# State-space stage: all loads issued at once, transposed input and output, rotary tables scaled first, a carries' buffer for each pair

## The chip, the cores and the metric

The kernel runs on eight cores of one Trainium2 chip. Each core has TensorE (PE), VectorE (DVE), ScalarE (ACT), GpSimd (POOL), SyncE (SP, which here only issues transfers) and 16 DMA engines. The time is the device time of the slowest core, in microseconds; the median of three runs is quoted. Cores 0 to 3 work on the first sequence of the batch, 4 to 7 on the second. Until the last two stages the four cores of a sequence compute the same; then each takes a quarter of the tokens. They exchange nothing.

## The reference

Eight layers on x of (2, 1024, 128), each with a residual; the first is the state-space layer, the only one that the change touches inside:

```python
xz = x @ W_in;  x_inner, z = split(xz)                  # 256 channels each
xc = silu(causal_conv4(x_inner) + conv_b)
dt = softplus(xc @ W_dt + b_dt);  Bm = xc @ W_B;  Cm = xc @ W_C     # state of 64
state_t = exp(-dt_t) * state_{t-1} + (dt_t * xc_t) outer Bm_t
y_t = state_t . Cm_t + D * xc_t
out = (y * silu(z)) @ W_out
```

Then follow two local-attention layers with a feed-forward part (stage tf, called twice; rotary embedding of queries and keys from tables of cosine and sine), causal attentions (single, rope, multi) and clipped linear layers. Stages run in the order mamba, tf, single, tf, rope, linear, multi, linear_own. All is in float32, apart from some attention parts.

## The kernel before, in words

The activations lie transposed, features on partitions: xT is 128 x 1024. Each engine's program is written out by hand, with waits on semaphores; `need(eng, sem, n)` is a wait if n is over 0. Between stages stands a gate: each of the four compute engines drains (line 153), adds one to stage_done, and waits until all four did. SP waits on the same count and then issues the next stage's loads.

**Start.** SP issues ident, xin (x with tokens on partitions), identb, meanw, headw, centrew and own (lines 222 to 228), 768 KB in all. TensorE waits for all of them, transposes x in eight pieces (L241), VectorE copies them into xT (L248). GpSimd sets constants and then runs 49 drains, each of which adds one to a semaphore of a later stage (L259). Behind the gate SP issues m_w (774 KB), m_qmat (640 KB), m_gmask (512 KB) and m_bdt (128 KB) on one semaphore (L305), then both layers' weights wl (1606.5 KB each, L233) and the rotary table rot0 (2048 KB, L234).

**State-space stage (mamba).** Layer norm (L184, L187 on TensorE, L192 to L198 on ScalarE, L203 on VectorE), in two halves of 512 tokens. Each half is multiplied by W_in (L317, four matmuls, two passes each), copied into m_xi (L588) and convolved on VectorE (L577 and three fused operations L581 for each of four groups). Then a prologue over four pairs of 128-token chunks computes, overlapped by pair: transposed inputs (L329) and the products with W_dt, W_B, W_C (L337), m_uu (L633), softplus, m_dtt, m_dtx, decays to the chunk's end (L347) and their exponentials m_ea (L471, two a pair: k = 0 and 1), m_xe on GpSimd (L526), the masked products m_gm (L563, one chunk on VectorE, one on GpSimd), the chunk's state contribution (`states`, L356) and the carried state m_hst (`carry`, L622 and L626, two steps a pair). m_ea has two buffers; ScalarE waits ahead of its first for m_xe and ahead of its second for the carries of the pair before.

The loop has 4 pairs times 8 steps. Step k: decay(k + 2) on TensorE (L400) into bank 5 + k % 3, its exponential m_ev on ScalarE (L514), m_xv = m_ev * m_dtx on GpSimd (L546; not at a pair's first step), two 256-column matmuls (L441: with m_hst at a pair's first step, else with m_xv), the product m_tv on VectorE (L681) and its accumulation (L655 at a pair's first step, else L659). Decay(0) waits until all carries are done, as bank 5 holds the states. At a later pair's steps the y of the pair before is turned (L418), given its skip (L666) and gated on GpSimd (L536); at pair 2, step 6, the first half's output (L408, `output(0)`) is put between. In pair 2, steps 1 to 4, GpSimd scales two pieces of the rotary table each behind its m_xv (L556, eight pieces of 512 columns) for stage tf.

**End.** Behind the last gate TensorE transposes the core's 256 columns xq (L2099), VectorE copies them (L2104), SP stores them (L2109).

## Time and profile before

| | us |
|---|---|
| median of 3 runs | 1134.17 (1133.15 to 1135.43) |
| the profiled execution, device time | 1132.36 |
| its span, core 5, first to last instruction | 1130.6 |
| spans of the eight cores | 1119.5 to 1130.6 |
| state-space stage ends (core 5) | 165.7 |
| busy: TensorE, VectorE, ScalarE, GpSimd | 942.5, 609.8, 569.7, 124.6 |

All rows are of core 5, the slowest of the profiled execution. A row of the timeline gives start, duration, engine, line, operation, output and inputs; rows of one kind that follow each other are merged (x4), and in brackets stands how long the engine was idle before and what released it. A float32 matmul appears as two passes. The granted clock of TensorE is a share of full speed: 1.00 is 2.4 GHz, 0.50 is 1.2 GHz.

### The profile page before, as it was taken

To read this page: it belongs to the slowest core of one execution; us is meant where nothing else is said; L and a number is where in the kernel's file an instruction comes from. 1 tells how busy PE (TensorE), PEld (TensorE's weight loads), DVE (VectorE), ACT (ScalarE), POOL (GpSimd) and SP (SyncE) were. 2 spreads that over 40 slices of the span, in tenths; PEclk is the share of its full clock that TensorE was granted. 3 is DMA by queue.
4 is the path that set the end of the run, shared out by engine and by line. 5 is a ranking of instruction groups with operands and counts; after the bars stand their busy time and mean duration, and the time that the engine had idled before them with its cause. 6 is when DMAs were issued, how large, how long until landed. Compare 5 with 4: busy or idle time off the path is not lost. (4 is left out here: it accounts for less than half of the span.)

```text
span 1130.6 us, 14990 instructions; the slowest of 8 cores (1119.5 to 1130.6 us)
## 1 busy us (share of the span) xinstructions
PE 942.5 (83%) x5785; PEld 476.0 (42%) x5785; DVE 609.8 (54%) x901; ACT 569.7 (50%) x809; POOL 124.6 (11%) x101
## 2 busy tenths in 40 slices
PE   5569777698998677789889677999999985799996
PEld 2336443344444233344444333622222222588885
DVE  1668555566655232556656343888888605434341
ACT  2433116677775324666777321076766762345442
POOL 1136844000000400000000030000000005000000
PEclk9889878999999878899999988999999998799999
DMA  6200014232140001331332027400000002200000
GB/s 220 73 1 1 0 36 119 64 88 72 38 95 20 14 1 35 83 82 33 90 83 50 1 82 128 78 1 1 1 1 1 1 1 85 44 1 1 1 1 8
DMA packets 20889, 48.98 MB, mean 43 GB/s; under 512 B 5465, under 2 KB 12049, under 8 KB 19473
## 3 DMA queue, kind: packets, MB, share of 16 engines
q1 hardware_dynamic: 20818, 48.01, 17.5%
q8 instruction: 47, 0.77, 0.3%
q14 instruction: 24, 0.20, 0.1%
HBM read 21.46 MB, written 1.72 MB: 21 GB/s over the span
## 5 line engine op out<-in xcount | busy, mean ns | idle before, releaser
L2055 DVE TENSOR_REDUCE ra_mx<-ps 128x1 f32<-128x512 f32 x256 | 162.1, 685 | 47.7 <-PE ps L1898 47.7
L2000 ACT ACTIVATE ra_pt<-ps 128x1024 f32<-128x1024 f32 x128 | 123.7, 1022 | 42.9 <-PE ps L1915 42.8
L1898 PE MATMUL ps<-ra_ks,ra_qs 72*128 72x512 bf16 x256 | 90.6, 385 | 9.3 <-DMA ra_ks<-parts 8.4
L1143 DVE TENSOR_TENSOR ab<-ps,rot 128x1024 f32<-128x1024 f32 x32 | 39.2, 1225 | 79.3 <-ACT sq L1051 55.4
L1915 PE MATMUL ps<-ra_qs,ra_ks 73*128 73x512 bf16 x256 | 75.6, 380 | 4.7 <-ACT ra_pt L2000 4.5
L882 PE MATMUL ps<-hA,wl 128*128 128x512 f32 x128 | 64.4, 626 | 7.2 <-DVE nT L203 6.5
L1928 PE MATMUL ps<-ra_pt,ra_vc 128*32 128x512 f32 x512 | 68.2, 605 | 0.6 <-ACT ra_pt L2000 0.6
L1065 ACT ACTIVATE pt<-ps 128x1024 f32<-128x1024 f32 x32 | 32.8, 1024 | 52.1 <-PE ps L905 51.7
L1429 PE MATMUL ps<-cm_qm,cm_kk 128*128 128x32 f32 (+7 forms) x256 | 55.5, 327 | 4.0 <-DVE cm_bm L1658 4.0
L1542 ACT ACTIVATE cm_pt<-ps 128x64 f32<-128x64 f32 (+3 forms) x64 | 26.2, 409 | 62.7 <-PE ps L1437 62.6
L968 PE MATMUL ps<-xcf,wl 128*128 128x512 f32 x96 | 47.7, 639 | 7.0 <-DVE xcf L1190 5.7
L1898 PEld LDWEIGHTS ps<-ra_ks,ra_qs 72*128 72x128 bf16 x256 | 21.0, 97 | 72.3 <-DVE ra_mx L2055 36.0
L1453 PE MATMUL ps<-cm_pt,cm_vc 128*128 128x32 f32 (+7 forms) x256 | 50.5, 325 | 0.0
L892 PE MATMUL ps<-sq,headw 64*64 64x512 f32 x256 | 36.6, 643 | 16.4 <-ACT pt L1065 16.4
L1161 DVE SCALAR_TENSOR_TENSOR qk<-ps,ab 128x1024 f32<-128x1024 f32 x32 | 39.2, 1225 | 20.4 <-ACT ps L1060 17.8
L1151 DVE TENSOR_TENSOR ab<-xw,rot 128x1024 f32<-128x1024 f32 x32 | 39.1, 1223 | 19.3 <-DMA xw<-xs 19.2
L1046 ACT ACTIVATE xs<-ps 128x1024 f32<-128x1024 f32 x32 | 32.8, 1024 | 32.1 <-PE ps L882 32.1
L514 ACT ACTIVATE m_ev<-ps 128x512 f32<-128x512 f32 x32 | 19.1, 597 | 56.2 <-PE ps L400 56.2
L1429 PEld LDWEIGHTS ps<-cm_qm,cm_kk 128*128 128x128 f32 x256 | 42.3, 195 | 11.9 <-issue 8.0
L1870 PE MATMUL ps<-ra_wo,ident 128*128 128x256 f32 (+1 forms) x132 | 46.6, 461 | 0.0
L928 PEld LDWEIGHTS ps<-vs,pt 128*64 128x64 f32 x512 | 34.1, 144 | 27.0 <-issue 27.0
L192 ACT ACTIVATE lns<-ps 128x512 f32<-128x512 f32 (+1 forms) x15 | 8.7, 583 | 72.5 <-PE ps L184 72.5
(267 smaller groups left out, 1842.0 us busy)
## 6 DMA issues: line engine op xcount, KB each, us to landing
xw<-xs SPq DMA_DIRECT2D x128, 128.0 KB, 2.3
vs<-va SPq DMA_DIRECT2D x24, 260.0 KB, 3.2
rot<-in_rot SPq DMA_DIRECT2D x2, 2048.0 KB, 15.8
wl<-in_wl SPq DMA_DIRECT2D x2, 1606.5 KB, 15.7
ra_qs<-parts SPq DMA_DIRECT2D x12, 192.0 KB
vs<-va SPq DMA_DIRECT2D x12, 130.0 KB, 3.5
parts<-ra_pc SPq DMA_DIRECT2D x6, 256.0 KB, 2.3
cm_w<-in_cm_w SPq DMA_DIRECT2D x1, 1536.0 KB, 7.6
```

What stands on the lines that cost most here:

```text
L882: mm = pe.matmul(bank[self.PROJ + j], wl[:, self.layer(u), w:w + P], hA[:, self.layer(u), u % NG * GW:(u % NG + 1) * GW], start=True, stop ...
L968: mm = pe.matmul(bank[b + x], wl[:, self.layer(u), w:w + P], xcf[:, :], start=True, stop=True)
L1143: v.tensor_tensor(ab[:, 0, :, :], ps[:, self.PROJ:self.PROJ + 2, :], rotl[l][:, 0, :, g * GW:(g + 1) * GW], ALU.mult).then_inc(self.rot_do ...
L1161: v.scalar_tensor_tensor(qk[:, q:kept + 1:kept - q, :], ps[:, self.NORM:self.NORM + 2, :], 1e12, ab[:, 0, :, :], ALU.min, ALU.mult).then_i ...
L1429: mm = pe.matmul(bank[e % 2][:, c0:c0 + q1 - q0], self.kk[:, n % 2, h, j * P:(j + 1) * P], self.qm[:, n % 2, h, q0:q1], start=h == 0, stop ...
L1453: mm = pe.matmul(bank[4 + u % 2][:, self.head_cols(h, q0 - base, q1 - base)], self.vc[:, n % 2, j, h, :], self.pt[:, e % 3, h * self.qw:h ...
L1870: pe.matmul(bank[6][:, 0:width], ident[:, :], self.wo[:, :, :].rearrange("p u f -> p (u f)")[:, 0:width], start=True, stop=True)
L1898: pe.matmul(bank[b], self.qs[0:self.TERMS, u, h, q0:q0 + P], self.ks[0:self.TERMS, u, h, a * GW:(a + 1) * GW], start=True, stop=True)\
L1915: mm = pe.matmul(bank[h], self.ks[0:self.TERMS + 1, u, h, j * P:(j + 1) * P], self.qs[0:self.TERMS + 1, u, h, half * GW:(half + 1) * GW], ...
L1928: mm = pe.matmul(bank[6][32 * h:32 * h + 32, :], self.vc[:, u, j, h, :], self.pt[:, e % 4, h % 2, :], start=j == 0, stop=j == TB - 1, skip ...
L2000: a.activation(self.pt[:, e % 4, :, :], ps[:, 2 * pair:2 * pair + 2, :], ACT.Exp, scale=float(RD) ** -0.5)\
L2055: v.tensor_reduce(self.mx2[:, z % 2, k:k + 1], bank[self.at("row", r)], AX_X, ALU.max).then_inc(self.max_done, 1)
```

## The change

- x comes transposed from the host and goes straight into xT, in two halves; the output is stored transposed from xq. Transposes, copies and their buffers go.
- SP issues every load of the start and of the state-space stage, wl and rot0 at once, ahead of the first gate, in a new order, with a semaphore of its own for m_w, for centrew and meanw, and for wl[0] with rot0 (table_loaded).
- TensorE first runs two 512-column matmuls on zeros of m_bct, whose memset moves ahead of the gate.
- The 49 drains move to the end of GpSimd's state-space program.
- GpSimd scales rot0 before its first m_xe instead of within pair 2.
- m_ea has a buffer for each pair, and ScalarE's two waits go. The room comes from m_xi, which now shares memory with m_xv and m_tv.
- The decays' ring is banks 6, 7, 5. Decays 0 and 1 wait only for m_ea; decay(2) stands behind step 0's matmuls and waits for all carries; the last pair's carry (one step) moves on VectorE behind step 0's product. The last pair has one state matmul instead of two.

The diff's core (changed lines; what is left out are names of buffers and semaphores, and waits on the renamed semaphores in stage tf):

```diff
-        xin, = scope(("xin", [P, NT, P]))
-        in_loaded, const_loaded = plain_sem("in_loaded"), plain_sem("const_loaded")
+        in_loaded, const_loaded, centre_loaded = plain_sem("in_loaded"), plain_sem("const_loaded"), plain_sem("centre_loaded")
+            sp.dma_start(centrew[:, :], ins["centrew"]).then_inc(centre_loaded, 16)
+            sp.dma_start(meanw[:, :], ins["meanw"]).then_inc(centre_loaded, 16)
+            for g in range(NG):
+                sp.dma_start(group(xT, g), ins["x"][:, g * GW:(g + 1) * GW]).then_inc(in_loaded, 16)
+            sp.dma_start(mamba.wm[:, :], ins["wm"]).then_inc(mamba.w_loaded, 16)
-            sp.dma_start(xin[:, :, :], ins["x"].rearrange("b (t p) f -> p (b t) f", p=P)).then_inc(in_loaded, 16)
-            sp.dma_start(meanw[:, :], ins["meanw"]).then_inc(const_loaded, 16)
-            sp.dma_start(centrew[:, :], ins["centrew"]).then_inc(const_loaded, 16)
-        def load_late_sp(sp):
-            for l in range(DEPTH):
-                sp.dma_start(wl[:, l, :], ins["wl"][l]).then_inc(wl_loaded, 16)
-            sp.dma_start(rotl[0][:, :, :, :], ins["rot"]).then_inc(wl_loaded, 16)
-        def load_pe(pe):
-            pe.wait_ge(const_loaded, 96)
-            pe.wait_ge(in_loaded, 16)
-            for t in range(NT):
-                mm = pe.transpose(bank[t // 4][:, (t % 4) * P:(t % 4 + 1) * P], xin[:, t, :], ident[:, :])
-                if t % 4 == 3:
-                    mm.then_inc(xpose_ready, 1)
-        def load_dve(v):
-            for g in range(NG):
-                v.wait_ge(xpose_ready, g + 1)
-                v.tensor_copy(group(xT, g), bank[g][:, :])
+            sp.dma_start(mamba.bdt[:, :], ins["b_dt"].partition_broadcast(P)).then_inc(mamba.loaded, 16)
+            sp.dma_start(mamba.qmat[:, :, :], ins["qmat"]).then_inc(mamba.loaded, 16)
+            sp.dma_start(mamba.gmask[:, :, :], ins["gmask"]).then_inc(mamba.loaded, 16)
+            sp.dma_start(wl[:, 0, :], ins["wl"][0]).then_inc(table_loaded, 16)
+            sp.dma_start(rotl[0][:, :, :, :], ins["rot"]).then_inc(table_loaded, 16)
+            sp.dma_start(wl[:, 1, :], ins["wl"][1]).then_inc(wl_loaded, 16)
+            p.memset(mamba.bct[:, :, :, :], 0.0).then_inc(mamba.pads_set, 1)
+        def seed_pool(p):
...
+            RING = (6, 7, 5)
...
-                    ("m_diag", [P, TB]), ("m_gm", [P, TB, NL, P]), ("m_ea", [P, 2, 2, 2, INNER]), ("m_xe", [P, 2, INNER]),
+                    ("m_diag", [P, TB]), ("m_gm", [P, TB, NL, P]), ("m_ea", [P, self.NP, 2, 2, INNER]), ("m_xe", [P, 2, INNER]),
+                self.xv, self.tv = xt[:, 0:3, :, :], xt[:, 3:6, :, :]
+                self.xi = xt.rearrange("p a b i -> p (a b i)")[:, 0:HALVES * NX].rearrange("p (h n) -> p h n", h=HALVES)
...
-                for dst, src in ((self.wm[:, :], ins["wm"]), (self.qmat[:, :, :], ins["qmat"]),
-                                 (self.gmask[:, :, :], ins["gmask"]), (self.bdt[:, :], ins["b_dt"].partition_broadcast(P))):
-                    sp.dma_start(dst, src).then_inc(self.loaded, 16)
+                pass
+                pe.wait_ge(self.pads_set, 1)
+                for k in range(2):
+                    pe.matmul(bank[3], self.bct[:, 0, 0, :], self.bct[:, 0:2, :, :], start=True, stop=True)
+                pe.wait_ge(centre_loaded, 32)
+                pe.wait_ge(in_loaded, 16 * NG)
-                pe.wait_ge(self.loaded, 64)
+                pe.wait_ge(self.w_loaded, 16)
...
+                pe.wait_ge(const_loaded, 64)
+                pe.wait_ge(self.loaded, 48)
...
-                    for b in range(2):
+                    for b in range(2 if m < self.NP - 1 else 1):
...
-                    if k == 0:
+                    if k < 2:
+                        pe.wait_ge(self.e_ready, self.ENDS - 1 + k)
+                    elif k == 2:
-                    elif k < 3:
-                        pe.wait_ge(self.e_ready, self.ENDS)
-                    if k >= 3:
+                    else:
-                    pe.matmul(bank[5 + k % 3], self.qmat[:, Q_IN if l == 0 else l - 1, :], self.dtt[:, 2 * m:2 * m + 2, :],
+                    pe.matmul(bank[self.RING[k % 3]], self.qmat[:, Q_IN if l == 0 else l - 1, :], self.dtt[:, 2 * m:2 * m + 2, :],
...
-                    if k + 2 < steps:
+                    if 0 < k < steps - 2:
...
+                    if k == 0:
+                        decay(2)
...
-                    if k == 0:
-                        need(a, self.x_ready, m - 1)
-                    else:
-                        need(a, self.h_done, 4 * (m - 1))
-                    a.activation(self.ea[:, m % 2, k, :, :], bank[6 + k].rearrange("p (b i) -> p b i", b=2), ACT.Exp,
+                    a.activation(self.ea[:, m, k, :, :], bank[6 + k].rearrange("p (b i) -> p b i", b=2), ACT.Exp,
...
-                    a.activation(self.ev[:, k % 4, :, :], bank[5 + k % 3].rearrange("p (b i) -> p b i", b=2), ACT.Exp,
+                    a.activation(self.ev[:, k % 4, :, :], bank[self.RING[k % 3]].rearrange("p (b i) -> p b i", b=2), ACT.Exp,
-                p.memset(self.bct[:, :, :, :], 0.0).then_inc(self.pads_set, 1)
-                p.wait_ge(self.loaded, 64)
+                p.wait_ge(table_loaded, 32)
+                for kind in range(2):
+                    for j in range(2):
+                        i = WL_V + V_QK + 2 * kind + j
+                        for g in range(NG):
+                            t = rotl[0][:, kind, j, g * GW:(g + 1) * GW]
+                            p.tensor_scalar(t, t, wl[:, 0, i:i + 1], None, ALU.mult).then_inc(tables_ready, 1)
+                p.wait_ge(self.loaded, 48)
...
-                        if m == 2:
-                            if l == 1:
-                                p.wait_ge(wl_loaded, 48)
-                            if l < 5:
-                                kind, j = divmod(l - 1, 2)
-                                i = WL_V + V_QK + 2 * kind + j
-                                for g in range(NG):
-                                    t = rotl[0][:, kind, j, g * GW:(g + 1) * GW]
-                                    p.tensor_scalar(t, t, wl[:, 0, i:i + 1], None, ALU.mult).then_inc(tables_ready, 1)
...
-                v.wait_ge(self.pads_set, 1)
-                v.wait_ge(self.loaded, 64)
+                v.wait_ge(self.pads_set, 3)
+                v.wait_ge(self.w_loaded, 16)
+                v.wait_ge(self.loaded, 48)
...
-                    for c in (2 * m, 2 * m + 1):
-                        if c == TB - 1:
-                            continue
+                    for c in (2 * m, 2 * m + 1)[:2 if m < self.NP - 1 else 1]:
...
+                    if k == 0:
+                        carry(self.NP - 1)
...
-        yout, = scope(("yout", [P, SQ // P, P]))
-        oxpose_ready, oxpose_used = plain_sem("oxpose_ready"), plain_sem("oxpose_used")
-        def store_pe(pe):
-            for t in range(SQ // P):
-                mm = pe.transpose(bank[0][:, t * P:(t + 1) * P], xq[:, t * P:(t + 1) * P], ident[:, :])
-            mm.then_inc(oxpose_ready, 1)
-        def store_dve(v):
-            v.wait_ge(oxpose_ready, 1)
-            v.tensor_copy(yout[:, :, :], bank[0][:, 0:SQ].rearrange("p (t f) -> p t f", f=P)).then_inc(oxpose_used, 1)
-            sp.wait_ge(oxpose_used, 1)
-            sp.dma_start(out.rearrange("(t p) f -> p t f", p=P), yout[:, :, :]).then_inc(stored, 16)
+            sp.dma_start(out, xq[:, :]).then_inc(stored, 16)
...
-                if stage is mamba:
-                    load_late_sp(sp)
-            load_pe(eng)
-            store_pe(eng)
...
+                if stage is mamba:
+                    seed_pool(eng)
...
-    cores = [{**shared, "x": np.ascontiguousarray(x[c // QUARTERS][None]), **core_constants(c % QUARTERS)} for c in range(CORES)]
+    cores = [{**shared, "x": np.ascontiguousarray(x[c // QUARTERS].T), **core_constants(c % QUARTERS)} for c in range(CORES)]
-    out = nc.dram_tensor("y", (SQ, P), F32, kind="ExternalOutput").ap()
+    out = nc.dram_tensor("y", (P, SQ), F32, kind="ExternalOutput").ap()
```

## Rows read from the trace of the kernel before

**Rows 1.** The page's first line.

```profile
span 1130.6 us, 14990 instructions; the slowest of 8 cores (1119.5 to 1130.6 us)
```

**Rows 2.** Busy time by stretch, core 5: stretch, us, each engine's busy us, clock, DMA.

```profile
85.78:99.56 13.78, 13.78 (x50) 9.12 (x49) 10.99 (x16) 4.78 (x8) 9.81 (x8) 1.00 0.00 0
99.56:115.02 15.46, 14.48 (x53) 9.43 (x52) 14.05 (x21) 4.78 (x8) 11.81 (x11) 1.00 0.01 1
115.02:140.99 25.97, 19.59 (x58) 11.01 (x57) 14.57 (x21) 4.78 (x8) 21.87 (x17) 0.87 0.00 0
```

**Rows 3.** Groups by line of GpSimd, 110 to 135 us.

```profile
L556 POOL TENSOR_SCALAR rot<-rot,wl 128x512 f32<-128x512 f32 x8 | 12.6, 1581 | 0.0
```

**Rows 4.** Timeline, start to convolution: start us, us, engine, line, operation [idle before].

```profile
9.79 3.51 PE L184 MATMUL ps<-xT,centrew 128*128 128x512 f32 x4 [0.81 <-DVEq L153]
...
15.65 0.69 DVE L203 TENSOR_TENSOR nT<-ps,lns 128x512 f32<-128x512 f32 x1 [5.95 <-ACT lns L198]
...
20.09 8.63 PE L317 MATMUL ps<-nT,m_w 128*128 128x512 f32 x16 [4.98 <-DMA m_bdt<-in_b_dt]
...
30.19 0.55 DVE L577 TENSOR_SCALAR m_xc<-m_xi,m_w 128x512 f32<-128x512 f32 x1
```

**Rows 5.** Transfers of the first 38 us: size of each, us from issue to landing.

```profile
rot<-in_rot SPq DMA_DIRECT2D x1, 2048.0 KB, 23.7
...
xin<-in_x SPq DMA_DIRECT2D x1, 512.0 KB, 4.7
```

**Rows 6.** Timeline of the DMA queue.

```profile
12.69 0.44 SPq L234 DMA_DIRECT2D rot<-in_rot  x1
```

**Rows 7.** GpSimd's memset in the timeline, and the drains of line 259.

```profile
9.83 1.80 POOL L519 MEMSET m_bct<- 128x2048 f32 x1
...
L259 POOLq DRAIN  x49: 34/34/171, 0.8 to 5.5; - x49
```

**Rows 8.** Timeline of VectorE and GpSimd, single rows from 30 to 126 us.

```profile
30.77 2.33 DVE L581 SCALAR_TENSOR_TENSOR m_xc<-m_xi,m_w,m_xc 128x512 f32<-128x512 f32 x3
...
51.31 1.26 POOL L526 TENSOR_TENSOR m_xe<-m_ea,m_dtx 128x512 f32<-128x512 f32 x1 [37.94 <-ACT m_ea L471]
...
70.18 2.92 POOL L563 TENSOR_TENSOR m_gm<-m_gmask,m_gs 128x896 f32<-128x896 f32 x1
...
71.09 2.28 DVE L622 TENSOR_TENSOR m_ht<-m_hst,m_ea 64x256 f32<-64x256 f32 x1
...
73.92 0.42 DVE L622 TENSOR_TENSOR m_ht<-m_hst,m_ea 64x256 f32<-64x256 f32 x1
...
125.44 0.92 DVE L659 TENSOR_TENSOR m_uu<-m_uu,m_tv 128x512 f32<-128x512 f32 x1
```

**Rows 9.** One line's operations: duration ns min/median/max, first and last start.

```profile
L659 DVE TENSOR_TENSOR m_uu<-m_uu,m_tv x28: 679/1024/1583, 90.9 to 157.2; 128x512 f32<-128x512 f32 x28
```

**Rows 10.** Timeline of TensorE around its pause behind the first pair's products.

```profile
37.60 4.04 PE L337 MATMUL ps<-m_w,m_xc 128*128 128x384 f32 x8
43.97 0.45 PE L365 MATMUL ps<-ident,m_bcs 128*128 128x128 f32 x2 [2.32 <-ACT m_bcs L495]
...
44.68 2.75 PE L337 MATMUL ps<-m_w,m_xc 128*128 128x384 f32 x8
```

**Rows 11.** Timeline of TensorE, last states and first decays.

```profile
79.17 1.94 PE L356 MATMUL ps<-m_xe,m_bcs 128*64 128x256 f32 x4 [2.30 <-DVE m_hst L626]
...
81.69 4.26 PE L400 MATMUL ps<-m_dtt,m_qmat 128*128 128x512 f32 x6 [0.57 <-DVE m_hst L626]
```

**Rows 12.** Timeline around the end of the state-space stage.

```profile
159.63 1.40 POOL L536 TENSOR_TENSOR m_zs<-m_zs,m_ee 128x256 f32<-128x256 f32 x2 [5.08 <-DVE m_ee L666]
...
165.70 3.78 PE L184 MATMUL ps<-xT,centrew 128*128 128x512 f32 x4 [0.83 <-DVEq L153]
```

**Rows 13.** Timeline of the program's end.

```profile
1127.04 0.69 PE L2099 MATMUL ps<-ident,xq 128*128 128x128 f32 x2 [1.45 <-DVEq L153]
...
1128.34 0.40 SPq L2109 DMA_DIRECT2D y<-yout  x1
```

More of the change, by code:

```diff
@@ L135, in build @@
         wl_loaded = plain_sem("wl_loaded")
+        table_loaded = plain_sem("table_loaded")
         tables_ready = plain_sem("tables_ready")
@@ L280, in __init__ @@
                     ("m_dtx", [P, TB, INNER]), ("m_bcs", [P, TB, P]), ("m_bct", [P, TB, 2, P]), ("m_dp", [P, 2, STATE]),
-                    ("m_diag", [P, TB]), ("m_gm", [P, TB, NL, P]), ("m_ea", [P, 2, 2, 2, INNER]), ("m_xe", [P, 2, INNER]),
-                    ("m_hst", [P, TB, INNER]), ("m_ht", [P, INNER]), ("m_ev", [P, 4, 2, INNER]), ("m_xv", [P, 3, 2, INNER]),
-                    ("m_tv", [P, 3, 2, INNER]), ("m_gs", [P, 2, 2, P]))
+                    ("m_diag", [P, TB]), ("m_gm", [P, TB, NL, P]), ("m_ea", [P, self.NP, 2, 2, INNER]), ("m_xe", [P, 2, INNER]),
+                    ("m_hst", [P, TB, INNER]), ("m_ht", [P, INNER]), ("m_ev", [P, 4, 2, INNER]), ("m_xt", [P, 6, 2, INNER]), ("m_gs", [P, 2, 2, P]))
+                self.xv, self.tv = xt[:, 0:3, :, :], xt[:, 3:6, :, :]
+                NX = S + TAPS - 1
+                self.xi = xt.rearrange("p a b i -> p (a b i)")[:, 0:HALVES * NX].rearrange("p (h n) -> p h n", h=HALVES)
                 self.ya = self.uu
@@ L525, in pool @@
                     need(p, self.y_ready, m)
[L526 removed]
+                    p.tensor_tensor(self.xe[:, :, :], self.ea[:, m, 0, :, :], self.dtx[:, 2 * m:2 * m + 2, :], ALU.mult)\
                         .then_inc(self.x_ready, 1)
@@ L629, in dve @@
                 v.wait_ge(self.pads_set, 3)
-                for i in range(self.NP + 3):
+                for i in range(self.NP + 2):
                     if i < self.NP:
@@ L803, in sp @@
                 if k == 0:
-                    sp.dma_start(rotl[1][:, :, :, :], ins["rot"]).then_inc(wl_loaded, 16)
+                    sp.dma_start(rotl[1][:, :, :, :], ins["rot"]).then_inc(table_loaded, 16)
                 def swap(n):
@@ L847, in pool @@
                 if k == 0:
-                    p.wait_ge(wl_loaded, 64)
+                    p.wait_ge(wl_loaded, 16)
+                    p.wait_ge(table_loaded, 48)
                     for kind in range(2):
@@ L980, in pe @@
                 pe.wait_ge(self.tab_loaded, 16 * (k + 1))
-                pe.wait_ge(wl_loaded, 48)
+                pe.wait_ge(wl_loaded, 16)
                 first, last = k * PAIRS, (k + 1) * PAIRS - 1
@@ L1213, in dve @@
                 ln_x.dve(v, 1 + 2 * k, lambda g: shift(first // CH + g))
-                v.wait_ge(wl_loaded, 48)
+                v.wait_ge(wl_loaded, 16)
                 rotate_own(first)
@@ L2243, in pack @@
     f = lambda n: np.asarray(a[n])
-    out = {"x": f("L0_attn_a_x"), "b_dt": f("L0_attn_a_b_dt")}
+    out = {"b_dt": f("L0_attn_a_b_dt")}
     dbc = np.concatenate([f("L0_attn_a_W_dt"), f("L0_attn_a_W_B"), f("L0_attn_a_W_C")], 1)
@@ L2306 @@
                                    core_ids=list(range(CORES))).results
-    y = np.stack([results[c]["y"] for c in range(CORES)]).reshape(x.shape[0], QUARTERS, SQ, P)
-    return np.ascontiguousarray(y.transpose(0, 2, 1, 3)).reshape(x.shape)
+    y = np.stack([results[c]["y"] for c in range(CORES)]).reshape(x.shape[0], QUARTERS, P, SQ)
+    return np.ascontiguousarray(y.transpose(0, 3, 1, 2)).reshape(x.shape)
 def core_constants(r):
```

18 lines of the change are left out of this document (7 added, 11 removed).

## Prediction

> **What bounds the kernel now.** First the page's head [rows 1]: 1130.6 us of span on the slowest of eight cores. The change touches almost nothing behind the state-space stage, so I looked at that stage alone: it ends at 165.7 us [rows 12]. A table of busy time by stretch covers its loop [rows 2].
>
> It has the first thing to see. The loop has four chunk pairs of eight steps. The first takes 13.78 us (1.72 a step) with TensorE busy in all of it; the second 15.46 us, with one transposition and the gating of y added; the third 25.97 us, with TensorE busy for only 19.6, but GpSimd for 21.9. The groups by line say what GpSimd does there besides: eight scalings of the rotary table, 12.6 us [rows 3].
>
> Second, the timeline of the first 31 us [rows 4]. TensorE begins the layer norm at 9.79, released by VectorE's drain of the first gate, behind load and transposition. The normed first half starts at 15.65, but the projection of L317 starts at 20.09, and its releaser is the transfer of m_bdt, the last of the four on one semaphore. Its 16 passes need 8.63 us, of which the first run at the lower of TensorE's two clocks. The convolution follows at 30.19, VectorE's alone.
>
> Third, the list of transfers [rows 5]: x took 4.7 us from issue to landing, the rotary table 23.7. So nothing but the queue's order holds the start back.
>
> The profiled execution took 1132.36 us, 1.8 more than its span, and 1.8 less than the median of the runs, 1134.17. The sum is made on the span; I subtract it from the median.
>
> **The front: 10.0 us less.** The transposed input takes away eight transposes and two copies ahead of the gate at 9.79. The gate now waits for the slowest of four engines. With the 49 drains of L259 (0.8 to 5.5 us) moved away, GpSimd's longest work is the memset of m_bct, 1.80 us [rows 7], so the gate opens at 0.8 + 1.80 and a little: 2.7. Two new 512-column matmuls on zeros follow, four passes like those of L184: 3.51 us for four at the lower clock, to 6.2. x is now issued third and fourth: with 0.44 us an issue (the table's [rows 6]) from 0.75 on, its second half at 2.1; with the 4.7 us of before it lands at 6 to 6.8. I take 6.2 for L184, now at full clock: L317's 8.63 us are four passes at 0.86 and twelve at 0.43, so four passes of work brought the full one. From L184's start to the first normed half were 5.86 + 0.69 us; two passes before the first square and some of L187 are now half as long, about 1 us less, so L317 may start at 6.2 + 5.5 = 11.7. Does m_w allow it? Ahead of and with it stand 1.4 MB. The second batch, 7.5 MB from m_w to the table, ran from 9.8 to the table's landing at 36.4 (issued at 12.7 [rows 6]): 280 GB/s. From 0.75, 1.4 MB are 5.2 us, so it lands at 6, with x's own pace (0.5 MB in 4.7 us, latency included) at 9 or 10: allowed. L317's 16 passes at full clock are 6.9 us (0.43 each, as 1.72 a step is four such), to 18.6; in rows 4 the convolution starts 1.47 us behind the last pass. It now starts at 20.2 rather than 30.19: -10.0. Bounds: -7 (x lands at 8, the lower clock stays) and -11.
>
> **The scaled tables move under the convolution: +2.1.** GpSimd waits for wl[0] and the table, 6.6 MB into the queue; at 280 GB/s that is 23.7 us behind 0.75, so 24.5. Its 12.6 us run to 37.2. GpSimd's next work, m_xe, was at 51.3, and comes 6.4 us earlier by this front and what follows below, at 45, so the scaling has 8 us to spare and costs GpSimd nothing. But the convolution runs from 20.2 to 31.5 without a disturbance (four groups of 2.82 us, each with three fused operations of 0.78 [rows 8]), and the last seven of its twelve fused operations read two tiles of the SBUF while GpSimd scales. What such company costs: L659, also two inputs, takes 0.68 us alone (its minimum [rows 9]) and 0.92 beside a scaling at 125.44, which is within GpSimd's unbroken work of the third pair. I take 0.3 for each of seven: +2.1. Bounds: 0, and the blocking that L622 shows: begun at 71.09 beside a masking of GpSimd that started at 70.18 and took 2.92, it lasted 2.28 against 0.42 and ended 0.27 us behind it. At one scaling's 1.58 us for each of seven that is +11.
>
> The Trainium skill (SBUF — State Buffer, "Who interferes with whom") says that a VectorE operation with two SBUF inputs and a GpSimd operation that reads SBUF exclude each other: the later one waits for the whole of the other. By this rule the sum would have +11 for +2.1; L622 agrees with it; L659 beside a scaling, longer by 0.24 us only, doesn't.
>
> **A restart of TensorE at the lower clock: +1.5.** Before, TensorE ended the first pair's input products at 41.64 and went on at 43.97, still at full clock: the second pair's eight passes (L337, 44.68) took 2.75 us, the first's 4.04 at mostly the lower clock [rows 10]. Now the convolution ends later against TensorE's part (by the 2.1), so its pause is 4.4 us rather than 2.3. A pause of 5.0 us, ahead of L317 [rows 4], brought the lower clock back. So 4.4 is likelier to do it than not; the same eight passes then cost 1.3 to 2.4 more, on the path. I take 1.5; bounds 0 and 2.4.
>
> **Carries' buffers, the last carry behind the first output: +0.2.** A buffer for each pair lets ScalarE's two waits ahead of m_ea go, but they stand on no path: states(3) at 79.17 waits for GpSimd's m_xe and for VectorE's carry(2), which are ordered as before. One of its two matmuls goes (0.97 us of 1.94), and decays 0 and 1 no longer wait for carry(3), so they begin at 80.1 rather than 81.69 [rows 11]: 1.6 gained. They end near 83.1, the first output at 83.9. Then comes the new wait: decay(2), and queued behind it decay(3) and output 1, wait for VectorE's first product (0.7, as L659), and carry(3), two operations of 0.4, the first of which waits for GpSimd's m_xv as L622 did: the state is done at 85.9, decay(2) 86.0 to 86.9, decay(3) to 87.7, output 1 from 87.7. Before, output 1 came one step behind output 0, at 85.78 + 1.72 = 87.5. The gain is given back: +0.2, bounds -1.5 and +1.5.
>
> **The third pair without the scaling: -9.5.** It becomes the second pair plus output(0), four passes of 0.43. Those wait for the gating, which in the second pair already held the steps up by 15.46 - 13.78 - 0.43 (the transposition) = 1.25; so they cost between 0.5 and 1.7, and I take 0.95. 15.46 + 0.95 = 16.4 against 25.97: -9.5. Bounds: -8.8 (all of output(0) shows) and -10.0.
>
> **The moved drains: +0.2.** GpSimd's last work in the stage ends at 161.03, the gate opens at 165.70 [rows 12]. 49 drains in 4.7 us [rows 7] end at 165.8: 0.1 to 0.3 late. Covered by the output's four passes and the last residual; were those four at full clock, 1.7 us of the drains would show.
>
> **The store: -1.3.** The transfer is issued at 1128.34, the gate opened at 1127.04 [rows 13]; the transposes and the copy between them go. The same bytes in rows twice as long: nothing more.
>
> **Sum.** -10.0 + 2.1 + 1.5 + 0.2 - 9.5 + 0.2 - 1.3 = -16.8: 1113.8 of span, 1117.4 for the median. A core differs from the next by up to 11 us in the end; the clocks' phases in later stages can shift by a us or two without a cause in the change.
>
> **Rivals.**
> - *No price for the company* (chance 0.2): the table lands late or a one-input scaling hardly disturbs, and the pause stays short. Then -10.0 + 0.2 - 9.5 + 0.2 - 1.3 = -20.4: 1113.8. For it: L659's 0.92 is a small addition, and line 577's operations have one input only. Against: L659 beside m_xv took 1.02 in the median.
> - *Full blocking* (0.1): +11 for +2.1, so -8: 1126. L622 speaks for it, L659 against.
> - *The first loads are late* (0.15): all cores now ask for everything at once; x at 8 and m_w at 12 or more, and L317 cold: 3 us of the front's gain go, -13.8: 1120.4. Against: x and m_w stand ahead of the rest.
> - *On the other side, slower* (0.025): the table comes so late that the scaling, now ahead of m_xe in GpSimd's order, holds back the whole stage. It costs from a landing at 45 - 12.6 = 32 us on, one for one, and makes the kernel slower from 32 + 17 = 49 us on (at 55: 1140). The queue would have to run at 140 GB/s instead of 280.
> - *No change that shows* (0.025): the state-space stage's end shifts, but the slowest core loses it later, or the front's gain and blocking at its worst cancel most of the rest: 1133.
>
> The forecast itself has 0.5. Its own range is 1115 to 1120. With the neighbours, 1111.5 to 1122.5: it takes in no price (1113.8), late loads (1120.4), and leaves out full blocking, the slower cases and tails. Faster by over 0.2% (2.3 us, about what a measurement of this kernel can tell): 0.95; within 0.025; slower 0.025.
>
> **What would show it.** L184 starts near 6.2, L317 near 11.7, not released by m_bdt; L577 starts near 20. The table's first scaling near 24.5, eight in 12.6 us, m_xe much later. Fused operations of L581 lengthen from 0.75 to about 1.05 once scaling starts; if to over 2, blocking. L337's second group 4 to 5 us rather than 2.75. States(3) to output 1 in 8.5 us as before. The third pair 16.4 us. The gate behind the stage released by GpSimd. I am wrong if the convolution is stretched by over 5 us, or if the third pair stays above 18.

## The result and the profile after

| | us |
|---|---|
| median of 20 runs after | 1126.99 (1116.52 to 1201.11) |
| median of the 20 runs before beside them | 1134.1 |
| ratio, 95% interval | 0.9900 [0.9869, 0.9931] |
| the profiled execution of after, span | 1132.71, 1130.9 |

The medians of all twenty runs differ by 7 us (0.6%), where 17 were forecast; 1126.99 lies 4.5 us above the range. The ratio says more, 1.0% or 11 us, because the ratios, here and below, leave out executions in which a whole die ran at a lower clock or which took over 1.5% more than the fastest of the same kernel, here four of the twenty of after.

The single times already say something: they are in two bunches. Nine lie between 1116.52 and 1120.58 (their middle 1119.8), nine between 1125.98 and 1134.68, the two others far above. In each of the nine of the upper bunch one or two pairs of neighbouring cores have a mean granted clock of 0.913 to 0.928 over the whole program; in the nine of the lower bunch no core is below 0.933. The profiled execution belongs to the upper bunch. Spans and clocks by core, after:

```profile
core 0: 1130.9 us, clock 0.920
core 1: 1125.0 us, clock 0.924
core 2: 1114.3 us, clock 0.942
core 3: 1105.4 us, clock 0.949
...
core 5: 1107.0 us, clock 0.948
core 6: 1115.2 us, clock 0.939
```

Cores 0 and 1 have a lower mean clock than the six others, whose longest span is 1115.2. Where it is lower, busy time by stretch shows (columns as in [rows 2]). Core 0, and under it core 5:

```profile
110.00:120.00 10.00, 10.00 (x30) 6.16 (x29) 7.38 (x11) 2.99 (x5) 5.87 (x7) 0.81 0.00 1
```

```profile
110.00:120.00 10.00, 10.00 (x38) 6.68 (x38) 8.47 (x12) 2.98 (x5) 6.76 (x6) 1.00 0.00 0
```

In the same ten microseconds of the loop TensorE is busy without a gap on both, gets 30 instructions done on one and 38 on the other, and is granted 0.81 against 1.00. TensorE's timeline on core 0 and on core 5 gives the price of one group of four passes, 1.23 instead of 1.03 us:

```profile
110.64 1.23 PE L441 MATMUL ps<-m_xt,m_gm 128*128 128x256 f32 x4
```

```profile
111.12 1.03 PE L441 MATMUL ps<-m_hst,m_bct 128*128 128x256 f32 x4
```

A step of the loop takes 2.10 us rather than 1.72, and the stage ends at 167.4 on core 0 and 168.0 on core 1, at 152 to 155 on the other six. Core 0 has the 0.81 earlier than in the loop: first in the last passes of the projection, where TensorE had been at 1.00, then 0.50 while it mostly waits for the convolution, and 0.81 again behind that:

```profile
15.00:19.00 4.00, 4.00 (x11) 1.74 (x10) 1.31 (x3) 1.89 (x3) 0.00 (x0) 1.00 1.03 303
20.00:24.00 4.00, 2.15 (x5) 0.54 (x3) 1.67 (x3) 1.09 (x2) 0.00 (x0) 0.81 0.99 332
26.00:34.00 8.00, 3.84 (x9) 2.60 (x10) 7.75 (x11) 1.89 (x3) 4.34 (x3) 0.50 0.63 235
42.00:70.00 28.00, 24.03 (x76) 12.97 (x74) 14.65 (x27) 13.41 (x29) 9.69 (x7) 0.81 0.00 1
```

So core 5, undisturbed, is the one to set beside the rows of before. The start in its timeline (compare [rows 4, 6, 7]):

```profile
2.75 3.39 PE L307 MATMUL ps<-m_bct 128*128 128x512 f32 x4 [2.75 <-POOLq L154]
7.77 1.95 PE L185 MATMUL ps<-xT,centrew 128*128 128x512 f32 x4 [1.63 <-DMA xT<-in_x]
...
13.08 7.11 PE L315 MATMUL ps<-nT,m_w 128*128 128x512 f32 x16 [1.47 <-DVE nT L204]
```

```profile
21.66 0.55 DVE L572 TENSOR_SCALAR m_xc<-m_xt,m_w 128x512 f32<-128x512 f32 x1
22.24 2.33 DVE L576 SCALAR_TENSOR_TENSOR m_xc<-m_xt,m_w,m_xc 128x512 f32<-128x512 f32 x3
...
27.30 0.92 DVE L572 TENSOR_SCALAR m_xc<-m_xt,m_w 128x512 f32<-128x512 f32 x1
28.25 2.63 DVE L576 SCALAR_TENSOR_TENSOR m_xc<-m_xt,m_w,m_xc 128x512 f32<-128x512 f32 x3
```

```profile
26.79 13.63 POOL L524 TENSOR_SCALAR rot<-rot,wl 128x512 f32<-128x512 f32 x8 [22.15 <-DMA rot<-in_rot]
```

The gate opens at 2.75, the layer norm starts with x's landing, the projection behind VectorE and no longer behind a transfer, and some of VectorE's operations lengthen once GpSimd scales. TensorE behind the convolution (compare [rows 10]):

```profile
36.80 0.69 PE L365 MATMUL ps<-ident,m_bcs 128*128 128x128 f32 x2 [3.06 <-ACT m_bcs L493]
...
38.13 3.55 PE L337 MATMUL ps<-m_w,m_xc 128*128 128x384 f32 x8
```

The wait is 3.06 instead of 2.32 us, and the second pair's passes begin at the lower clock. The states' end and the first output (compare [rows 11]):

```profile
72.55 1.08 PE L356 MATMUL ps<-m_xe,m_bcs 128*64 128x256 f32 x2 [2.31 <-DVE m_hst L620]
...
77.14 1.11 PE L441 MATMUL ps<-m_hst,m_bct 128*128 128x256 f32 x4
...
80.10 3.21 PE L400 MATMUL ps<-m_dtt,m_qmat 128*128 128x512 f32 x4 [1.84 <-DVE m_hst L620]
```

The new wait for the carries stands there as a pause of 1.84 us. The four decay passes behind it take 3.21 us: TensorE was granted 0.50 there, from 81 to 84 us. Output 1 (the y matmuls of the loop's second step) starts at 83.10, 10.55 us behind the last states, where before had 8.3 and the forecast 8.5. The pairs (compare [rows 2]): the first takes 18.52 us instead of 13.78, as its first output is early and the new wait stands in it; the second is unchanged on this core; the third takes 16.36 instead of 25.97.

```profile
77.14:95.66 18.52, 16.68 (x51) 10.22 (x50) 11.65 (x18) 5.38 (x9) 9.72 (x8) 0.90 0.00 0
95.66:111.12 15.46, 14.48 (x53) 9.43 (x52) 14.06 (x21) 4.78 (x8) 11.62 (x10) 1.00 0.01 2
111.12:127.48 16.36, 16.20 (x58) 10.19 (x57) 13.72 (x21) 4.78 (x8) 10.38 (x9) 1.00 0.00 0
```

And the end (compare [rows 12, 13]): the gate is released by GpSimd's own queue, and the store is issued 0.05 us behind the last sum (it ends at 1104.84); before, it was issued 1.38 us behind it.

```profile
152.37 3.68 PE L185 MATMUL ps<-xT,centrew 128*128 128x512 f32 x4 [1.00 <-POOLq L154]
...
1104.89 0.34 SPq L2093 DMA_DIRECT2D y<-xq  x1
```

### The profile page after: what moved, and what is told of

The parts are those of the page before. It is cut to its first block and busy times, and to the rows that moved or that the text cites. A ratio compares the mean times of both kernels' runs of the same rounds, so it can differ in the third digit from the quotient of the medians.

```text
span 1130.9 us, 14930 instructions; the slowest of 8 cores (1105.4 to 1130.9 us)
## 1 busy us (share of the span) xinstructions
PE 951.8 (84%) x5736; PEld 484.0 (43%) x5777; DVE 603.0 (53%) x898; ACT 569.8 (50%) x809; POOL 125.8 (11%) x101
## 3 DMA queue, kind: packets, MB, share of 16 engines
HBM read 21.46 MB, written 1.72 MB: 20 GB/s over the span
```

## The experiments

Each kernel starts from the changed one. Times are ratios to the kernel before on the same chip, with their 95% intervals; 0.001 is 1.1 us. Three chips took part: the first four kernels ran on one, the last on a third, the others on the second.

**Theories.** A: the mechanisms are those forecast, at nearly the forecast sizes, and the median is lifted by the pair of cores at 0.81. B: a term of the sum itself is wrong by some 10 us.

**The changed kernel again, three times.** No edit.

> The changed kernel as it is, once more, to see how often a neighbouring pair of cores holds a granted clock of 0.81 from some 35 us to the end of the state-space stage. Theory 1 (the change brings it): about half of the executions show a pair whose span is 10 us or more over the other six cores (time 1126 to 1133 us), the rest 1117 to 1121. Theory 2 (it comes by chance, as often before the change): no more often than in the kernel before, where 3 of 20 had such a time; then mostly 1117 to 1121.

> The changed kernel once more, unchanged, with the span and granted clock of each core of every execution. If the lower clock of a neighbouring pair of cores (0.92 over the program, some 15 us longer) belongs to this kernel wherever it runs, about 9 in 20 executions show it here too, and the median lies at 1119 to 1127. If it comes and goes with the chip or the hour, whatever the kernel, the executions of the kernel before that are taken on the same chip in between show it as often, or neither shows it and the median is 1119 again.

> The changed kernel a fourth time, for the lower clock of a neighbouring pair of cores. Two sets of executions so far show it in none of eleven, the first set in nine of twenty. If it belongs to the place and the hour, a third set shows it either often or never, and the kernel before, run in between, shows it about as often as this one. If this kernel brings it, it comes here in some executions of this kernel and in none of the kernel before. Without it the median is 1117 to 1120.

Measured: 0.9859 [0.9834, 0.9884], 0.9867 [0.9828, 0.9906] and 0.9869 [0.9850, 0.9888]; the twelve executions behind them took 1115.27 to 1124.24 us, and in none has a pair of cores a mean clock below 0.93. So without the pair the change is worth 1.4%, 15 us, and 1134.17 x 0.9865 = 1118.8. That supports A.

Whether the changed kernel brings the pair's clock is another question. In the profiles of the three copies all cores have 1.00 in the loop from its first steps on. But the level of 0.81 is there too, for 2 to 6 us from 18 to 22 us on, and always on both cores of a pair: on six cores of the first copy and on all eight of the two others. Core 4 of the second copy:

```profile
19.50:24.00 4.50, 2.46 (x5) 0.67 (x3) 1.83 (x3) 1.08 (x2) 0.00 (x0) 0.81 1.00 350
...
83.00:140.00 57.00, 53.08 (x188) 33.98 (x187) 49.98 (x66) 17.24 (x29) 37.10 (x30) 1.00 0.00 1
```

Every profile of a kernel with the change's front has such a stretch, the experiments below included; the one profile of the kernel before has 0.81 on no core at any time. The result's profile differs in that it stayed on two cores. On record against a tie to the change stands this: on the third chip a pair ran lower in the kernel *before*, more weakly: cores 2 and 3 had 0.928 to 0.930 in their mean in three of nine executions, which took 1136.1, 1137.6 and 1141.4 us, the six others 1132.7 to 1137.6. And of the 20 runs before beside the result, three took 1145 to 1147, with no clocks on record. One execution of carry_first (below) had cores 4 to 7 at 0.92 and took 1135.0. So it is open whether the change makes the level likelier, and why the lower mean clock came in nine of twenty executions of one set and in none of twelve later.

**Scaling back in pair 2.**

```diff
-                p.wait_ge(table_loaded, 32)
-                for kind in range(2):
...
+                        if m == 2:
+                            if l == 1:
+                                p.wait_ge(table_loaded, 32)
+                            if l < 5:
+                                kind, j = divmod(l - 1, 2)
...
```

> The changed kernel with the rotary scaling back in the third pair. Theory: the third pair takes 25.5 us instead of 16.4 (+9.2), the convolution is undisturbed (each group of four operations 2.82 us instead of 3.6: -1.5 to -3.0), and TensorE's second group of input products takes 2.75 us again if its pause shrinks (-0.8 to -1.3). Net +4.5 to +7 against the changed kernel. Rival, full blocking under the convolution: net 0 or less.

Measured: 0.9923 [0.9898, 0.9948], 6 to 7 us above the copies. The part was forecast as -9.5 + 2.1 + 1.5 = -5.9. The stretches say the same. From output 1 to the last pair's first output it is 54.6 us in the median of the cores against 45.9 in after_again (before: 54.1); the convolution 10.6 against 12.0; first m_uu to the first m_xe 8.65 against 11.3; last m_xe to output 1 12.7 against 11.5. That makes 5.9.

**Scaling between the states.** GpSimd does two pieces behind each pair's masked matrix, where it waits.

```diff
+                    if m == 0:
+                        p.wait_ge(table_loaded, 32)
+                    kind, j = divmod(m, 2)
...
+                        p.tensor_scalar(t, t, wl[:, 0, i:i + 1], None, ALU.mult).then_inc(tables_ready, 1)
```

> The eight scalings of the rotary table are moved from under the convolution into GpSimd's idle time between the steps of the states: two of them (3.2 us) behind each pair's masked matrix, where GpSimd waits 4.6 us and more. If the scaling's company costs what the last pair's comparison says (from the convolution's start to output 0 53.2 us without it, 56.3 with it), the stage ends 3 us earlier than in the changed kernel, at some 150.8 instead of 153.9, and the time is about 1116. If those 3 us are the late restart of TensorE alone and not GpSimd's company, or if the company merely moves to the states' VectorE work, the time stays at 1119.

Measured: 0.9839 [0.9819, 0.9858], 2.3 to 3.4 us faster than the copies. In GpSimd's timeline (core 5) there is room: the two pieces end at 49.27, and m_xe, released at 50.83, still waits for TensorE.

```profile
46.16 3.11 POOL L533 TENSOR_SCALAR rot<-rot,wl 128x512 f32<-128x512 f32 x2
50.83 1.27 POOL L523 TENSOR_TENSOR m_xe<-m_ea,m_dtx 128x512 f32<-128x512 f32 x1 [1.56 <-PE ps L356]
```

The convolution's last group is again undisturbed on VectorE:

```profile
30.21 0.54 DVE L572 TENSOR_SCALAR m_xc<-m_xt,m_w 128x512 f32<-128x512 f32 x1
30.79 2.33 DVE L576 SCALAR_TENSOR_TENSOR m_xc<-m_xt,m_w,m_xc 128x512 f32<-128x512 f32 x3
```

And TensorE's second group of eight passes takes 2.75 us on all eight cores, as it does in the kernel above and the one below: without the scaling beside the convolution it begins at the higher clock.

**Scaling in one block behind the convolution.**

```diff
+                p.wait_ge(self.x_copied, HALVES * NG + TAPS * HALVES * NG)
```

> The scalings stay in one block but wait for the convolution's last operation, so that nothing runs beside the convolution and 12.5 us of GpSimd lie from 34 to 46 us. If the company beside the convolution is the cost (1.0 us on the convolution and the later restart behind it), the convolution takes 10.7 instead of 11.7 us and the first m_uu comes 2 us earlier, and then the first m_xe, due at 43 to 45, waits for the block until 46 and gives 1 to 3 us back: time 1117 to 1119, above scale_between's 1116.7. If the company costs nothing, this is 1 to 3 us slower than the changed kernel, 1120 to 1122.

Measured: 0.9881 [0.9862, 0.9900], no better than the copies: 1120.7, where 1117 to 1119 was expected. The convolution takes 10.6 us, as without company, but now the block itself is in the way; GpSimd's timeline of core 0 has m_xe without any idle time ahead of it:

```profile
33.21 12.34 POOL L525 TENSOR_SCALAR rot<-rot,wl 128x512 f32<-128x512 f32 x8 [28.57 <-DVE m_xc L577]
45.52 1.26 POOL L531 TENSOR_TENSOR m_xe<-m_ea,m_dtx 128x512 f32<-128x512 f32 x1
```

**The carry ahead of output 0.** Order and waits of before for decays, ring and last carry; the single last state matmul stays.

```diff
-                    if k < 2:
-                        pe.wait_ge(self.e_ready, self.ENDS - 1 + k)
-                    elif k == 2:
+                    if k == 0:
                         pe.wait_ge(self.h_done, 2 * (TB - 1))
...
-                    if k == 0:
-                        decay(2)
...
-                    if k == 0:
-                        carry(self.NP - 1)
```

> The changed kernel with the last carry back ahead of the loop (decay order, banks and waits as before the change, one state matmul less). My forecast said the deferred carry costs +0.2 us; the trace of the changed kernel shows 10.55 us from the last states to output 1 on an undisturbed core, against 8.3 before. Theory (the new wait costs 2 us): this kernel is 1.5 to 2.5 us less than the changed one, with 8.3 us for that stretch. Rival (the stretch is longer because TensorE is at the lower clock for another reason): it stays above 10 us and the time is the same.

Measured: 0.9824 [0.9801, 0.9846], 4 to 5 us faster than the changed kernel. So this part of the change is a loss. From the last m_xe to output 1 the cores' medians are 10.9 us against 11.5. (The 8.3 us from the last states that I expected did not come on core 5: 9.5, its six decay passes being at the lower clock for the most part, 5.49 us instead of the 4.26 of [rows 11].) More comes later: from output 1 to the last pair's first output 44.5 against 45.9. These make 2.0. The rest of the 4 to 5 is on the slowest core, whose last residual (the sum that ends the stage) starts at 152.0 instead of 156.6; but that core was late ahead of the edit already, with 4.95 us for its second group of passes where no core of carry_first has over 4.44. How much of this rest is owed to the edit is not shown. On top of the moved scaling (both together, below) the same edit is worth 3 us.

The loss has two forms, and a core has one or the other. The pairs on core 5 show the first, in after_again and then with this edit and the scaling between the states (kernel best, below):

```profile
75.09:91.92 16.83, 15.13 (x51) 9.58 (x50) 12.56 (x16) 5.37 (x9) 9.72 (x8) 0.99 0.00 0
91.92:108.79 16.87, 14.70 (x53) 9.35 (x52) 16.20 (x22) 4.78 (x8) 11.53 (x10) 1.00 0.01 1
```

```profile
77.63:91.40 13.77, 13.77 (x49) 9.12 (x48) 11.00 (x16) 4.78 (x8) 9.22 (x8) 1.00 0.00 0
91.40:106.86 15.46, 14.48 (x54) 9.43 (x53) 14.06 (x21) 4.78 (x8) 11.62 (x10) 1.00 0.01 2
```

Core 5 of after_again has its new pause in the first pair, and its second pair is 1.4 us longer too, though the carry is long done. The scaling's place isn't the reason: carry_first, which leaves it under the convolution, has 15.46 for the second pair on all eight cores. VectorE's timeline shows where the 1.4 us come from. Behind the carry three products of GpSimd come in one burst, and the two operations of L649 beside them take 2.53 us; in best, L647, the same two, take 1.15:

```profile
80.94 0.69 DVE L675 TENSOR_TENSOR m_xt<-m_ev,ps 128x512 f32<-128x512 f32 x1 [2.94 <-PE ps L441]
81.54 2.53 DVE L649 SCALAR_TENSOR_TENSOR m_uu<-m_dtx,m_diag,m_xt 128x256 f32<-128x256 f32 x2
```

```profile
79.89 3.90 POOL L550 TENSOR_TENSOR m_xt<-m_ev,m_dtx 128x512 f32<-128x512 f32 x3 [2.62 <-ACT m_ev L512]
```

```profile
81.02 1.15 DVE L647 SCALAR_TENSOR_TENSOR m_uu<-m_dtx,m_diag,m_xt 128x256 f32<-128x256 f32 x2
```

This reading of it is argued from the rows: VectorE starts the loop behind TensorE and catches up only at the gating, where TensorE waits for GpSimd longer by 1.2 us. TensorE in after_again and in best:

```profile
106.97 1.13 PE L441 MATMUL ps<-m_xt,m_gm 128*128 128x256 f32 x4 [2.17 <-POOL m_xt L550]
```

```profile
105.03 1.13 PE L441 MATMUL ps<-m_xt,m_gm 128*128 128x256 f32 x4 [0.98 <-POOL m_xt L548]
```

This form is on 17 of the 24 cores of the three copies: output 1 comes 11.50 us behind the last m_xe, the second pair takes 16.87. The seven others, and core 5 of the result above, have the second form: TensorE falls to the lower clock behind the new pause, output 1 comes 12.7 us behind the last m_xe, and the second pair takes 15.46 as before. TensorE behind the pause, core 5 of after_again (first form) and core 3 of it (second form):

```profile
78.05 1.99 PE L400 MATMUL ps<-m_dtt,m_qmat 128*128 128x512 f32 x4 [1.70 <-DVE m_hst L620]
```

```profile
82.76 3.50 PE L400 MATMUL ps<-m_dtt,m_qmat 128*128 128x512 f32 x4 [1.89 <-DVE m_hst L620]
```

In both forms the last pair's first output starts 56.8 to 57.1 us behind the last m_xe, against 54.8 in the median of carry_first and 54.2 of best. So the price is the same, and only the place differs.

**Both together.**

> scale_between and carry_first together: the scalings between the steps of the states, and the last pair's carry and the third decay matrix ahead of output 0, where the kernel before had them. If the two costs are separate, their gains add: 1119.1 less 3 less 5, about 1111, the stage ending near 148. If both were the same wait seen twice, the time is that of the better one, 1114.

Measured: 0.9812 [0.9793, 0.9831]: 1113.1 us in the median, 21 less than before and 6 less than the changed kernel. Had the gains added, it would have been the expected 1111; they add for the most part. The cores draw together: the last residual of the stage starts at 147.0 to 149.7 us, in after_again at 149.1 to 156.6.

**The start.** x ahead of the two small matrices:

```diff
+            for g in range(NG):
+                sp.dma_start(group(xT, g), ins["x"][:, g * GW:(g + 1) * GW]).then_inc(in_loaded, 16)
             sp.dma_start(centrew[:, :], ins["centrew"]).then_inc(centre_loaded, 16)
```

> The two loads of x are issued ahead of those of the two small matrices. If the convolution starts 2 to 3 us later than forecast because x lands late behind other issues, the layernorm starts by 1 us earlier and the convolution at 22 to 22.5 instead of 21 to 24; time about 1118. If the loads' order makes no difference to their landing, or the two small matrices are then what comes last, the start and the time (1119) stay.

Measured: 0.9866 [0.9843, 0.9888]; the convolution starts at 21.0 in the median (21.2 to 22.4 in the copies). No effect that these runs can tell. With it on top of both together:

> The three edits together: scalings between the steps of the states, carry and third decay matrix ahead of output 0, the loads of x ahead of the small matrices. If the layernorm is released by x alone, the convolution starts up to 0.7 us earlier than with the first two, and the time is 1112 to 1113 (1113.1 with the first two on another chip). If it makes no difference in the slowest core, 1113.1.

0.9813 [0.9797, 0.9829]: equal to best, which ran on the same chip.

The two matmuls on zeros taken away:

```diff
-                pe.wait_ge(self.pads_set, 1)
-                for k in range(2):
-                    pe.matmul(bank[3], self.bct[:, 0, 0, :], self.bct[:, 0:2, :, :], start=True, stop=True)
```

> The changed kernel without the two matmuls on zeros ahead of the layer norm. If they bring the pair's lower clock, no execution shows it: times of 1117 to 1122 only, and 0 to 2 us more than the undisturbed changed kernel, as the layer norm then starts at the lower of the two levels. If they don't, it is as frequent as in the changed kernel. For the term of the front: L185 starts at the same 7.1 to 7.8 us, as x's landing holds it; if the matmuls held it, it starts earlier.

Measured: 0.9900 [0.9876, 0.9923], 3.5 to 4.6 us slower. TensorE on core 5 then does its first four passes at the lower clock, 3.75 us instead of 1.95, and the projection starts 1.75 later:

```profile
7.77 3.75 PE L185 MATMUL ps<-xT,centrew 128*128 128x512 f32 x4 [7.77 <-DMA xT<-in_x]
...
14.83 7.10 PE L312 MATMUL ps<-nT,m_w 128*128 128x512 f32 x16 [1.47 <-DVE nT L204]
```

So they pay. The convolution starts at 23.4 in the median of the cores (copies 21.2 to 22.4), so the start explains 1 to 2 us of that; the rest lies behind it and is not accounted for. None of the four executions behind the ratio shows the pair at 0.92, but neither do the copies, so the run says nothing on whether the two matmuls bring it.

**The pause behind the first pair filled.** Three matmuls of 256 columns on zeros:

```diff
+                    if i == 0:
+                        for k in range(3):
+                            pe.matmul(bank[7][:, 0:2 * P], self.bct[:, 0, 0, :], self.bct[:, 0, :, :], start=True, stop=True)
```

> Three matmuls of 256 columns on zeros fill TensorE's wait of 3.1 to 3.6 us between the first pair's input products and the transposes of m_bcs; results go to a bank that is written anew before it is read. Some 2.6 us at the lower clock, so nothing is late by them. If the second pair's eight passes (3.55 to 4.95 us) are slow because that wait brings the lower clock back, they take 2.75 us here, the first m_xe comes 9.8 instead of 11.4 us after the first m_uu on most cores, and the time is 1 to 2 us lower: 1117 to 1118. If the lower clock comes from the pause ahead of the first products alone, or ScalarE sets this stretch, both durations and the 1119 stay.

Measured: the eight passes take 2.75 us on all eight cores; in the three copies 17 of 24 cores had 3.6 to 5.0. TensorE's timeline on core 7:

```profile
35.64 1.46 PE L383 MATMUL ps<-m_bct 128*128 128x256 f32 x6
38.42 0.44 PE L365 MATMUL ps<-ident,m_bcs 128*128 128x128 f32 x2 [1.32 <-ACT m_bcs L496]
...
39.13 2.75 PE L337 MATMUL ps<-m_w,m_xc 128*128 128x384 f32 x8
```

The first m_xe comes 9.8 us behind the first m_uu instead of 10.7 to 11.5, and no core's last residual is later than 153.4 (copies: up to 156.6). The mechanism is shown. Yet the ratio is 0.9866 [0.9833, 0.9899], like the copies'. This was the chip on which cores 2 and 3 ran lower in the kernel before; here core 3 was slowest in the profile, clock 0.934, with 968 us behind the stage where the cores' median is 960.5. In that part cores 2 and 3, and no others, have nine short stretches at 0.81. The expected 1 to 2 us of gain in time are therefore not shown.

## Why the prediction was wrong

The direction was right, with 0.95. The value failed at a step that the forecast put at nothing: it took the loop's passes at full clock on every core ("1.72 a step") and allowed the clocks "a us or two". In nine of the twenty executions of the result one or two pairs of neighbouring cores had a mean clock of some 0.92; in the one of them that was profiled the pair was at 0.81 in that loop, 2.10 us a step. The slowest core is the time. Such an execution took 6 to 15 us more than the middle of the others, and a core of such a pair 9 to 23 us more than the median of the cores without it. That turned the -16.8 into -7. Where it is absent, 1118.8 to 1119.8 us stand against 1117.4, inside the range. Why the pair had this clock stays open.

The terms, against the same stretches in the three copies (medians over the eight cores, in the order of the copies; the medians of before in the second column; the last row ends at the last pair's first output):

| stretch | before | forecast | copies |
|---|---|---|---|
| start to convolution | 31.45 | -10.0 | -9.8, -9.1, -10.3 |
| convolution's first to last start | 10.6 | +2.1 | +1.4, +1.2, +0.9 |
| first m_uu to first m_xe | 9.55 | +1.5 | +1.8, +1.9, +1.2 |
| last m_xe to output 1 | 11.3 | +0.2 | +0.2, +0.2, +0.2 |
| output 1 to the last pair's first | 54.1 | -9.5 | -8.2, -8.2, -8.2 |

- **The front** held as a sum, on the cores' median; core 5 alone gained 8.5. Inside it one start was late: x landed at 7.8 instead of 6.2 us, and the first four passes then cost 1.95, as foretold, at full clock. m_w was not in the way.
- **The scaling under the convolution** was taken for seven fused operations longer by 0.3. The company was shorter: the table landed at 26.8 on core 5 and between 26.4 and 30.8 on the eight, instead of at 24.5. The price of one lengthening was right: a fused operation that has it takes 1.06 us instead of 0.75 (0.98 to 1.18 over all cores). But only some have it, on core 5 two of the six beside a scaling; and there the one-input operations, which the forecast put at nothing, went from 0.54 to 0.92, so that the two kinds together make the 1.4. Single rows of VectorE and GpSimd, core 5 of the changed kernel:

```profile
28.80 1.64 POOL L524 TENSOR_SCALAR rot<-rot,wl 128x512 f32<-128x512 f32 x1
...
29.04 1.06 DVE L576 SCALAR_TENSOR_TENSOR m_xc<-m_xt,m_w,m_xc 128x512 f32<-128x512 f32 x1
```

The fused operation begins behind the scaling and ends at 30.10, ahead of the scaling's end at 30.44. So full blocking is refuted for a fused operation beside a one-input scaling. The Trainium skill (SBUF — State Buffer, "Who interferes with whom") has a VectorE operation with two SBUF inputs and a GpSimd operation that reads SBUF exclude each other for the whole operation; by that the 0.75 would have grown by what is left of the scaling, 1.4 us here, and it grew by 0.3.
- **The restart** came on two cores of three, and filling the pause took it away everywhere, as did moving the scaling from beside the convolution (scale_pair2, scale_between, scale_after_conv: 2.75 us on all 24 cores; one core of best_x_first still had 3.67). The pause was shorter than forecast (3.06 us on core 5, not 4.4) and brought the lower clock even so; in the kernel before, cores 6 and 7 had it already (3.7 us for the eight passes). 1.5 was right in the mean, but the core that decides has more: 5.0 us instead of 2.75. The two terms together are what moving the scaling between the states gives back, 2.3 to 3.4 us, as against the forecast's 3.6.
- **The carry behind the first output** is the term that was mis-sized. In the median it was +0.2 to output 1, as forecast. What failed is that the account stopped there: on two cores of three 1.4 us come due in the second pair, behind a burst of GpSimd's beside VectorE, and on the third the same amount stands ahead of output 1 (12.7 us where before had 11.3), because the decay passes behind the new wait were priced at full clock (0.43 each) and ran at the lower one. And +0.2 was the balance of a gain and a loss that need not come together: one state matmul less without the new order gives 10.3 to 10.9 where before had 11.3. Against that the new order costs 2 us in the stretches. Undone, the time falls by 3 to 5 us.
- **The third pair**: 16.36 us against 16.4. The stretch in the table has 8.2 instead of 9.5 because in the median it contains the second pair's 1.4; in best it is 44.5, -9.6.
- **The moved drains** release the gate (a pause of 1.00 us on TensorE against 0.83 in rows 12, +0.2), and **the store** is issued 1.3 us earlier behind the last sum. Both as said.

Rivals: "no price for the company" fell with the lengthened operations, "full blocking" as above (its 1126 is the measured median to within 1 us, by coincidence: the convolution took 1 us more, not 11), "the first loads are late" has a third of its sentence (x at 7.8) and not its consequence, the slow table did not come.

## What to carry to other kernels

- An edit that moves a wait behind the first step of a loop is priced through to the loop's next tight place: what it leaves behind on another engine comes due there. Here it was 1.4 us, a pair later, or as much at once where TensorE's clock fell in the wait.
- Work with time to spare belongs in holes that its engine has anyway, in pieces of their size: 3.1 us in a wait of 4.6 left m_xe waiting for TensorE as before; the block of 12.5 cost 2 to 3 us more beside the convolution and no less behind it.
- Where the slowest of eight cores is the time, a mechanism that strikes some cores is priced at the worst, and the single runs are looked at before the median is believed.

## What the runs showed of the hardware that was not expected

- TensorE's granted clock can be 0.81, between its two levels, on two neighbouring cores while others of the same die have 1.00 in the same loop. On cores 0 and 1 of the result's profile it came at 20 us, in the projection's last passes and with no pause before; it gave way to 0.50 in the pauses, came back behind them, and was gone behind 180 us. In the other profiles of changed kernels it came at 18 to 23 us, for 2 to 7 us. In the nine slower executions the lower mean was on cores 0 and 1, 2 and 3, or 6 and 7, and twice on two pairs at once (0, 1, 6 and 7; 4 to 7).
- GpSimd's scaling, one input, lengthens a VectorE operation with one SBUF input as well: 0.54 to 0.69 or 0.92 us. Its own operations lengthen too, from 1.56 to as much as 2.1 us.
- The part of the program that no edit touches, from the end of the stage on, took 948 to 971 us from one core and execution to the next. Differences of under 5 us between two kernels can't be read from one profile's span; the stretches of the stage can.
